# Exact value products of the second attention: 32 columns of weights, two heads issued together

## The chip, the cores and the metric

The kernel runs on one core of a Trainium2 chip. The metric is the device time of one execution in microseconds (us). The time before is 2230.96 us, the median of three runs (2228.96 to 2231.68 us).

## What is computed

Six blocks work on 8 x 512 tokens of 128 features: a feed-forward block, attention L0, the feed-forward block again, a mixture of experts, attention L1, and the mixture of experts again. The change touches attention L1 alone: 16 heads of only 8 features each, causal, with a bias that grows linearly with distance.

```python
kqv = x @ W_kqv + b_kqv
k, q, v = jnp.split(kqv, 3, axis=-1)          # each reshaped to (b, s, 16, 8)
attn = jnp.einsum('bqhd,bkhd->bhqk', q, k) * (1.0 / jnp.sqrt(jnp.float32(D)))
bias = slopes[:, None, None] * jnp.tril(rel)
bias = jnp.where(j > i, NEG_INF, bias)
attn = jax.nn.softmax(attn + bias[None], axis=-1)
y = jnp.einsum('bhqk,bkhd->bqhd', attn, v).reshape(b, s, e)
return y @ W_proj + b_proj
```

## The kernel before, in words

`narrow_attention` (L805) is attention L1. It first sets up weights and a layer norm in a block of its own (`pre`), and then runs a hand-ordered pipeline over 8 batches x 16 heads = 128 heads. Each engine has its own list of work, and semaphores tie the lists together; within an engine the order is as written. Batches 1 to 6 are a hardware loop (`Fori`), the first and the last are written out.

For each head `h` (with `n = 16*b + h`, `hh = h % 8`) TensorE does, in `batch`:

- `turn(n, p, 0)`, `turn(n, p, 1)`: seven 128x128 transposes (L1064) of the exponentials into the PSUM banks `pt`;
- `other`: at most of the heads one more piece of work: `project` (L1022 to L1024), `back`, `forth`, `out_project` or `values`; head 15 of a batch has none;
- `turn(n, p, 2)`: the last three transposes, for the first 256 queries;
- `scores(b, h + 2)`: four matmuls (L1037) whose contraction is 32 rows of `st`, one group of rows for each head;
- `mix(b, h, n)`: probabilities times values, summed into the one bank `po` over 8 heads.

The probabilities of queries 256 to 511 (`LATE` = 256) go into `mix` as a rounded part `PTh` and a rest `PTl` (both fp32r), four matmuls each (L1086). Those of queries 0 to 255 go in unsplit, as `PTf` in plain fp32: two matmuls (L1091), one over 256 columns and one over 128, which the chip runs as two records each. These are the exact products. In all of them the weights are 128 columns of `Vm[u]`. `Vm[u]` holds for each head 16 columns of values (8 rounded, 8 rest) in a field of zeros, laid out with a step of 144 columns, so that the 128 columns taken for head `hh` have its values at columns `16*hh` and zeros elsewhere; each head's sum thus falls on its own 16 rows of `po`. `stop` of the last exact product of `hh == 7` ends the sum, and `mix_ok` lets ScalarE copy `po` out (`take`).

ScalarE makes, for each head: `high` twice (`PTh`, L1199), the copy of `pt[2]` to `PTf` at every fourth head (L1227), a projection step at some heads (L1183), and four exponentials of the next head (L1192). VectorE makes `low` twice (`PTl`, L1277), the copy to `PTf` at the other heads (L1309), a projection step at some heads (L1253), and four bias-and-maximum steps (L1268) of head `h + 2`. There is one `PTf`. GpSimd fills `Vm[u]` in `spread` (L998, L1004), 4 + 4 operations of 128x64 for each half batch, once `mix_ok` says that the half before last is through. VectorE clears both `Vm` in the first block (L873).

Of the kernel before, what the change touches and what calls it, by code (L numbers as in the profile page):

```python
# [15 lines left out]
F = mybir.dt.float32  # L16
# [39 lines left out]
def program(nc, x_in, wqT, wkT, wvT, wp, bp, table, wg0, wu0, wd0,  # L56
# [3 lines left out]
    def sbuf(ctx, name, shape, dt=F):  # L60
        return ctx.enter_context(nc.sbuf_tensor(name, shape, dt))
# [21 lines left out]
    with top:  # L83
# [721 lines left out]
        def narrow_attention(tag, scale, w_kqv, b_dup, v_bias, p_full, p_dup, p_bias, pick, slope):  # L805
# [8 lines left out]


            G4, HH = 4, 8
            with ExitStack() as ctx:
                Wh = sbuf(ctx, f"{tag}Wh", [P, 2, G4, P], FR)
                Wl = sbuf(ctx, f"{tag}Wl", [P, 2, G4, P], FR)
# [4 lines left out]
                bd = sbuf(ctx, f"{tag}bd", [P, 2, G4])  # L824
                bz = sbuf(ctx, f"{tag}bz", [P, 2, G4])
                pk = sbuf(ctx, f"{tag}pk", [P, 2])
                Vm = [sbuf(ctx, f"{tag}Vm{i}", [P, QT, HH * (P + 16)], FR) for i in range(2)]


                with ExitStack() as pre:  # L830
# [112 lines left out]
                LATE = S // 2  # L943
                PTh = sbuf(ctx, f"{tag}PTh", [P, QT, S - LATE], FR)
                PTl = sbuf(ctx, f"{tag}PTl", [P, QT, S - LATE], FR)
                PTf = sbuf(ctx, f"{tag}PTf", [P, 3 * P])
                OT = sbuf(ctx, f"{tag}OT", [P, S])
                O = sbuf(ctx, f"{tag}O", [P, QT, HH, 2 * D1])
                OTn = sbuf(ctx, f"{tag}OTn", [P, S])
# [26 lines left out]
                with nc.Block() as block:  # L976
                    @block.gpsimd
                    def _(pool):
                        def copy(dst, src):


                            return nc.gpsimd.tensor_tensor(dst, src, one[:].broadcast_to([P, S]), ALU.mult)

                        def batch(b):
                            if not is_first(b):
                                pool.wait_ge(v_ok, b)
                            copy(XTc[:, 0, :], XTh[:, bass.ds(b * S, S)].bitcast(F))
                            copy(XTc[:, 1, :], XTl[:, bass.ds(b * S, S)].bitcast(F)).then_inc(xtc_ok, 1)

                        def spread(b, u):  # L990

                            if not is_first(b):
                                pool.wait_ge(mix_ok, 2 * b + u - 1)
                            if u == 0:
                                pool.wait_ge(vs_ok, b + 1)
                            to = Vm[u][:].rearrange("p j (h c) -> p j h c", h=HH)
                            for j in range(QT):
                                v = nc.gpsimd.tensor_tensor(  # L998
                                    to[:, j, :, 0:D1], Vs[:, j, u * HH:(u + 1) * HH, :],
                                    one[:].unsqueeze(2).broadcast_to([P, HH, D1]), ALU.mult)  # L1000
                            v.then_inc(vm_ok, 1)
                            pool.wait_ge(vm_ok, 4 * b + 2 * u + 1)
                            for j in range(QT):
                                v = nc.gpsimd.tensor_tensor(  # L1004
                                    to[:, j, :, D1:2 * D1], Vs[:, j, u * HH:(u + 1) * HH, :],
                                    to[:, j, :, 0:D1].bitcast(F), ALU.subtract)
                            v.then_inc(vm_ok, 1)

                        batch(0)
                        spread(0, 0)  # L1010
                        spread(0, 1)
                        with pool.Fori(1, B) as b:
                            batch(b)
                            spread(b, 0)
                            spread(b, 1)

                    @block.tensor
                    def _(pe):
# [50 lines left out]
                        def mix(b, h, n):  # L1069

                            u, hh = h // HH, h % HH
                            U = 2 * b + u
                            if hh == 0:
                                pe.wait_ge(vm_ok, 2 * U + 2)
                                if not is_first(U):
                                    pe.wait_ge(ot_ok, U)


                            for PT, ready in ((PTh, hi_ok), (PTl, lo_ok)):
                                for j in (0, 1, 2, 3) if hh == 0 and PT is PTh else (3, 2, 1, 0):  # L1080
                                    if j == 3 and not (hh == 0 and PT is PTh):
                                        pe.wait_ge(ready, 2 * n + 1)
                                    elif j in (0, 2):
                                        pe.wait_ge(ready, 2 * n + 2)
                                    at = max(LATE, j * P)
                                    nc.tensor.matmul(po[:, at:S], Vm[u][:, j, hh * P:(hh + 1) * P], PT[:, j, at - LATE:],  # L1086
                                                     start=(hh == 0 and PT is PTh and j == 0),
                                                     stop=False)
                            pe.wait_ge(full_ok[h % 2], 8 * b + h // 2 + 1)
                            for j in range(2):  # L1090
                                m = nc.tensor.matmul(po[:, j * P:LATE], Vm[u][:, j, hh * P:(hh + 1) * P].bitcast(F),  # L1091
                                                     PTf[:, 2 * j * P:(2 + j) * P], start=False,
                                                     stop=(hh == HH - 1 and j == 1))
                            if hh == HH - 1:
                                m.then_inc(mix_ok, 1)

                        def back(U):

# [80 lines left out]
                    def _(act):  # L1179
# [6 lines left out]
                        def exponentials(b, h):  # L1186
                            b, h, n = head(b, h)
                            p, u = h % 2, h // HH
                            for i in ORDER:
                                act.wait_ge(max_ok, 4 * n + ORDER.index(i) + 1)  # L1190
                                s = prob[p][:, START[i]:START[i] + (i + 1) * P]
                                nc.scalar.activation(s, s, ACT.Exp, bias=negmax[p][:, i:i + 1], scale=-1.0,  # L1192
                                                     accum_out=total[u][:, i, h % HH:h % HH + 1]).then_inc(exp_ok, 1)

                        def high(n, k):

# [20 lines left out]
                        def batch(b):  # L1217
                            for h in range(H):
                                n, hh, U = b * H + h, h % HH, 2 * b + h // HH
                                before = not is_first(U)  # L1220
                                if hh == 0 and before:
                                    take(U - 1)
                                high(n, 0)
                                high(n, 1)
                                if h % 4 == 2:
                                    act.wait_ge(t_ok, 3 * n + 3)
                                    nc.scalar.activation(PTf[:], pt[2][:, 0:3 * P], ACT.Copy).then_inc(full_ok[0], 1)  # L1227
                                if hh in (0, 1, 4, 5) and not past(b, h // G4 * G4 + G4):
                                    low(b + (h // G4 + 1) // 4, (h // G4 + 1) % 4, hh % 4)
                                if hh == 3 and before:  # L1230
                                    take_divided(U - 1)
                                if h == 7 and not past(b + 1, 0):
                                    values(b + 1)
                                if not past(b, h + 1):
                                    exponentials(b, h + 1)
# [13 lines left out]
                    def _(dve):  # L1249
# [50 lines left out]
                        def batch(b):  # L1300
                            for h in range(H):
                                n, hh, u = b * H + h, h % HH, h // HH
                                U = 2 * b + u
                                before = not is_first(U)
                                low(n, 0)
                                low(n, 1)
                                if h % 4 != 2:
                                    dve.wait_ge(t_ok, 3 * n + 3)
                                    nc.vector.tensor_copy(PTf[:], pt[2][:, 0:3 * P]).then_inc(full_ok[h % 2], 1)  # L1309
                                if hh in (0, 1, 4, 5) and not past(b, h // G4 * G4 + G4):  # L1310
                                    stack(b + (h // G4 + 1) // 4, (h // G4 + 1) % 4, hh % 4)
                                if hh == 2 and before:
                                    divide(b - 1 + u, 1 - u)
                                if hh == 6 and before:
                                    add(b - 1 + u, U - 1)
                                if not past(b, h + 2):
                                    maxima(b, h + 2)
# [542 lines left out]
```

## Time and profile before

| | |
|---|---|
| median of three runs | 2230.96 us |
| the profiled execution | 2232.74 us |
| its span, first to last instruction | 2231.0 us |
| TensorE busy, whole span | 1858.0 us (83%) |
| VectorE, ScalarE, GpSimd busy | 1350.8, 1252.8, 598.1 us |
| pipeline of attention L1 | about 1400 to 1956 us |
| in it, in 560 us: TensorE, ScalarE, VectorE busy | 556.95, 485.13, 470.78 us |
| granted TensorE clock, 1410 to 1950 us | 1.00 |

The profile lists instructions by source line. A matmul has two records: PEld, the load of its 128 or fewer weight columns, and PE, the pass of the moving columns. They overlap, and the ends of PE records are modelled, so that the distance between starts tells more than a duration. A plain fp32 matmul has two pairs of such records.

### The profile page before, as it was taken

What the parts mean: (1) busy time and instruction counts of PE and PEld (TensorE: products, weight loads), DVE (VectorE), ACT (ScalarE), POOL (GpSimd) and SP (SyncE); (2) the same over time, 40 slices, a digit from 0 to 9 for tenths busy, and PEclk for the clock granted to TensorE, in tenths of its full rate; (3) what the DMA queues carried; (4) which work ended last, traced back from release to release, by engine and by line L of the source; (5) the groups of instructions that cost most, each with busy time, mean ns of one, the idle gap of its engine ahead of it and who ended that gap; (6) DMA issues with size and microseconds to landing.
All of it is one profiled execution on the core that took longest, in us unless ns stands there. A gap on an engine that the chain in (4) does not pass through costs nothing. (4 is left out here: it accounts for less than half of the span.)

```text
span 2231.0 us, 46248 instructions
## 1 busy us (share of the span) xinstructions
PE 1858.0 (83%) x12962; PEld 1706.3 (76%) x12962; DVE 1350.8 (61%) x5539; ACT 1252.8 (56%) x3401; POOL 598.1 (27%) x814
## 2 busy tenths in 40 slices
PE   7689999999999999989425842999999999932584
PEld 5579999999999999977315841888888888821584
DVE  6655555555555555557643438788888888864342
ACT  2247667667676676653112311888888888811231
POOL 1232323222332222210363541101101010036354
PEclk9779999999999999999657975999999999965797
DMA  6300000000000000000113430000000000011343
GB/s 146 96 25 0 0 0 0 0 0 0 0 0 0 0 0 0 0 11 1 55 51 80 90 64 1 1 1 1 1 0 1 1 1 0 1 55 54 77 88 56
DMA packets 74371, 53.51 MB, mean 24 GB/s; under 512 B 6552, under 2 KB 68634, under 8 KB 73952
## 3 DMA queue, kind: packets, MB, share of 16 engines
q1 hardware_dynamic: 58656, 42.19, 7.0%
q0 software_dynamic: 15616, 10.23, 3.4%
q8 instruction: 34, 0.56, 0.1%
q14 instruction: 65, 0.53, 0.1%
HBM read 30.48 MB, written 27.70 MB: 26 GB/s over the span
## 5 line engine op out<-in xcount | busy, mean ns | idle before, releaser
L708 ACT ACTIVATE a0prob<-a0prob,a0nm 128x512 f32<-128x512 f32 (+3 forms) x512 | 286.3, 565 | 250.1 <-DVE a0nm L764 250.1
L764 DVE CUSTOM_DVE_ANT_0 a0prob<-a0ps,a0bc 128x512 f32<-128x512 f32 (+3 forms) x512 | 230.7, 485 | 265.9 <-issue 265.9
L652 PE MATMUL a0pg<-a0V,a0PT 128*128 128x128 f32 x2560 | 326.8, 275 | 0.8 <-DVE x L779 0.5
L652 PEld LDWEIGHTS a0pg<-a0V,a0PT 128*128 128x128 f32 x2560 | 316.3, 191 | 11.6 <-issue 1.2
L1192 ACT ACTIVATE a1prob<-a1prob,a1nm 128x512 f32<-128x512 f32 (+3 forms) x512 | 280.1, 553 | 1.1 <-DVE a1nm L1268 1.1
L1268 DVE CUSTOM_DVE_ANT_0 a1prob<-a1ps,a1bias 128x512 f32<-128x512 f32 (+3 forms) x512 | 222.3, 486 | 3.5 <-issue 3.4
L541 POOL TENSOR_TENSOR a0Mc<-a0Mh,one 128x128 fp32r<-128x128 f32 x128 | 51.2, 400 | 559.3 <-PE a0pg L596 554.6
L1277 DVE TENSOR_TENSOR a1PTl<-a1pt,a1PTh 128x512 fp32r<-128x512 f32 (+1 forms) x256 | 147.8, 619 | 80.5 <-ACT a1PTh L1199 80.5
L715 ACT ACTIVATE a0PT<-a0pt 128x512 f32<-128x512 f32 (+1 forms) x384 | 188.0, 524 | 13.3 <-PE a0pt L636 3.6
L636 PE MATMUL a0pt<-ident,a0prob 128*128 128x128 f32 x1280 | 181.8, 273 | 0.0
L1064 PE MATMUL a1pt<-ident,a1prob 128*128 128x128 f32 x1280 | 180.7, 274 | 0.3 <-ACT a1prob L1192 0.3
L608 PE MATMUL a0ps<-XTh,a0Gh 128*128 (+2 forms) x512 | 177.0, 346 | 1.4 <-DVE a0Gl L750 1.4
L610 PE MATMUL a0ps<-XTl,a0Gh 128*128 (+2 forms) x512 | 166.6, 325 | 0.0
L750 DVE TENSOR_TENSOR a0Gl<-a0pg,a0Gh 128x512 fp32r<-128x512 f32 x128 | 88.5, 691 | 128.7 <-ACT a0Gh L695 128.7
L609 PE MATMUL a0ps<-XTh,a0Gl 128*128 (+2 forms) x512 | 166.1, 324 | 0.0
L1064 PEld LDWEIGHTS a1pt<-ident,a1prob 128*128 128x128 f32 x1280 | 150.0, 142 | 9.4 <-ACT a1prob L1192 0.6
L1199 ACT ACTIVATE a1PTh<-a1pt 128x512 fp32r<-128x512 f32 (+1 forms) x256 | 125.5, 542 | 50.7 <-PE a1pt L1064 50.7
L636 PEld LDWEIGHTS a0pt<-ident,a0prob 128*128 128x128 f32 x1280 | 147.9, 142 | 0.0
L779 DVE SCALAR_TENSOR_TENSOR x<-a0pg,a0inv,x 128x128 f32 (+1 forms) x512 | 143.5, 343 | 5.1 <-PE a0pg L652 5.1
L998 POOL TENSOR_TENSOR a1Vm<-a1Vs,one 128x64 fp32r<-128x64 f32 x64 | 16.7, 292 | 451.5 <-PE a1po L1091 442.0
L541 POOL TENSOR_TENSOR a0bc<-a0bias,one 128x512 f32<-128x512 f32 x128 | 133.3, 1041 | 4.9 <-DVE a0nm L764 4.9
L1037 PE MATMUL a1ps<-a1st 32*128 32x512 f32 (+3 forms) x512 | 116.7, 347 | 1.7 <-DVE a1st L1253 1.7
(392 smaller groups left out, 4529.5 us busy)
## 6 DMA issues: line engine op xcount, KB each, us to landing
m1w<-in_W SPq DMA_DIRECT2D x24, 256.0 KB, 3.3
m2w<-in_W SPq DMA_DIRECT2D x24, 256.0 KB, 3.4
m1slots<-zeros SPq DMA_DIRECT2D x8, 330.0 KB, 6.6
m2slots<-zeros SPq DMA_DIRECT2D x8, 330.0 KB, 8.6
m1in<-m1slots SPq DMA_DIRECT2D x8, 330.0 KB, 3.7
m2in<-m2slots SPq DMA_DIRECT2D x8, 330.0 KB, 3.7
skew<-a0rows SPq DMA_DIRECT2D x1, 2056.0 KB, 9.7
x<-in_x SPq DMA_DIRECT2D x4, 512.0 KB, 5.9
```

Of the source, the lines that this page charges most:

```text
L541: return nc.gpsimd.tensor_tensor(dst, src, one[:].broadcast_to([P, dst.shape[-1]]), ALU.mult)
L608: nc.tensor.matmul(o, Gh[:, q], XTh[:, cols], start=True, stop=False)
L609: nc.tensor.matmul(o, Gl[:, q], XTh[:, cols], start=False, stop=False)
L610: s = nc.tensor.matmul(o, Gh[:, q], XTl[:, cols], start=False, stop=True)
L636: t = nc.tensor.transpose(pt[k % 2][:, o:o + P], prob[p][:, START[i] + j * P:START[i] + (j + 1) * P], ident[:])
L652: y = nc.tensor.matmul(o, PT[:, b], V[vp][:, j, p, :], start=(j == 0), stop=(j == i))
L708: nc.scalar.activation(s, s, ACT.Exp, bias=negmax[p][:, i:i + 1], scale=-1.0, accum_out=total[p][:, i:i + 1]).then_inc(exp_ok, 1)
L715: nc.scalar.activation(PT[:, o:o + w], pt[k % 2][:, 0:w], ACT.Copy).then_inc(tc_ok, 1)
L764: nc.vector.tensor_tensor_reduce(out=prob[p][:, START[i]:START[i] + w], in0=bank[:, at:at + w], in1=bc[p][:, S - w:S], scale=-1.0, scalar= ...
L1064: t = nc.tensor.transpose(pt[k][:, o:o + P], prob[p][:, START[i] + j * P:START[i] + (j + 1) * P], ident[:])
L1192: nc.scalar.activation(s, s, ACT.Exp, bias=negmax[p][:, i:i + 1], scale=-1.0, accum_out=total[u][:, i, h % HH:h % HH + 1]).then_inc(exp_ok, 1)
L1268: nc.vector.tensor_tensor_reduce(out=prob[p][:, START[i]:START[i] + w], in0=bank[:, at:at + w], in1=bias[:, h, S - w:S], scale=-1.0, scala ...
```

## The change

The values in `Vm[u]` move: four slots with a step of 160 columns, twice (`a` = 0 and 1), the 16 values of head `hh` at offset `16*a` of slot `hh % 4`, with `a = hh // 4`. The 128 columns taken for head `hh` now have its values at column `32*(hh % 4) + 16*(hh // 4)`, and so do the rows of `po`; `place` and `pdup` move the sums of the exponentials and the projection's rows in the same way. The fp32r products keep 128 columns. The exact products take only the 32 columns of their slot and write only 32 rows of `po`. They aren't made at even heads; at each odd head `pair` makes those of both heads, first block `j = 0` of the even and of the odd head, then block `j = 1` of both. At `hh == 7` `pair` stands between the `PTh` and the `PTl` products. `PTf` becomes two buffers. `spread` needs twice as many operations, of 128x32.

```diff
+            def place(hh):
+                return hh % 4 * 2 + hh // 4
...
-                Vm = [sbuf(ctx, f"{tag}Vm{i}", [P, QT, HH * (P + 16)], FR) for i in range(2)]
+                Vm = [sbuf(ctx, f"{tag}Vm{i}", [P, QT, 2, 4 * P + 128], FR) for i in range(2)]
...
-                PTf = sbuf(ctx, f"{tag}PTf", [P, 3 * P])
+                PTf = [sbuf(ctx, f"{tag}PTf{i}", [P, 3 * P]) for i in range(2)]
...
                             for j in range(QT):
-                                v = nc.gpsimd.tensor_tensor(
-                                    to[:, j, :, 0:D1], Vs[:, j, u * HH:(u + 1) * HH, :],
-                                    one[:].unsqueeze(2).broadcast_to([P, HH, D1]), ALU.mult)
+                                for a in range(2):
+                                    h = u * HH + a * G4
+                                    to = Vm[u][:, j, a, 0:4 * (P + 32)].rearrange("p (h c) -> p h c", c=P + 32)
+                                    v = nc.gpsimd.tensor_tensor(
+                                        to[:, :, a * 16:a * 16 + D1], Vs[:, j, h:h + G4, :],
+                                        one[:].unsqueeze(2).broadcast_to([P, G4, D1]), ALU.mult)
...
+                            def pair():
+
+                                for g in (h - 1, h):
+                                    pe.wait_ge(full_ok[g % 2], 8 * b + g // 2 + 1)
+                                for j in range(2):
+                                    for g in (hh - 1, hh):
+                                        at = g % 4 * (P + 32)
+                                        nc.tensor.matmul(po[g % 4 * 32:g % 4 * 32 + 32, j * P:LATE],
+                                                         Vm[u][:, j, g // 4, at:at + 32].bitcast(F),
+                                                         PTf[g % 2][:, 2 * j * P:(2 + j) * P], start=False, stop=False)
+
                             for PT, ready in ((PTh, hi_ok), (PTl, lo_ok)):
+                                if hh == HH - 1 and PT is PTl:
+                                    pair()
...
-                            pe.wait_ge(full_ok[h % 2], 8 * b + h // 2 + 1)
-                            for j in range(2):
-                                m = nc.tensor.matmul(po[:, j * P:LATE], Vm[u][:, j, hh * P:(hh + 1) * P].bitcast(F),
-                                                     PTf[:, 2 * j * P:(2 + j) * P], start=False,
-                                                     stop=(hh == HH - 1 and j == 1))
                             if hh == HH - 1:
                                 m.then_inc(mix_ok, 1)
+                            elif h % 2 == 1:
+                                pair()
...
-                                    nc.vector.tensor_copy(PTf[:], pt[2][:, 0:3 * P]).then_inc(full_ok[h % 2], 1)
+                                    nc.vector.tensor_copy(PTf[h % 2][:], pt[2][:, 0:3 * P]).then_inc(full_ok[h % 2], 1)
```

## Rows read from the trace of the kernel before

**Rows 1.** The page: busy time by engine, and TensorE in 40 slices (tenths).

```profile
PE 1858.0 (83%) x12962; PEld 1706.3 (76%) x12962; DVE 1350.8 (61%) x5539; ACT 1252.8 (56%) x3401; POOL 598.1 (27%) x814
PE   7689999999999999989425842999999999932584
```

**Rows 2.** Stretches of 100 us: busy us of each engine, then the granted clock.

```profile
1700.00:1800.00 100.00, 99.93 (x697) 88.81 (x697) 84.51 (x336) 87.13 (x254) 8.61 (x26) 1.00 0.00 0
```

**Rows 3.** Waits, 1400 to 1960 us: who for whom, us, times, longest.

```profile
DVE a1PTl L1277 <- ACT a1PTh L1199: 80.5, 123, 2.4
ACT a1PTh L1199 <- PE a1pt L1064: 50.7, 112, 1.9
PEld a1ps L1037 <- issue: 21.0, 126, 0.2
```

**Rows 4.** Groups by line and shape, 1400 to 1960 us: busy us, mean ns, idle before.

```profile
L1091 PEld LDWEIGHTS a1po<-a1PTf,a1Vm 128*128 128x128 f32 x512 | 87.6, 189 | 7.0
L1091 PE MATMUL a1po<-a1PTf,a1Vm 128*128 128x256 f32 x256 | 76.6, 381 | 0.0
L1091 PE MATMUL a1po<-a1PTf,a1Vm 128*128 128x128 f32 x256 | 49.1, 274 | 0.0
```

**Rows 5.** Timeline of TensorE, end of head 8: start us, us, what, count.

```profile
1508.53 0.28 PE L1086 MATMUL a1po<-a1PTl,a1Vm 128*128 128x256 f32 x1
...
1508.65 0.38 PE L1091 MATMUL a1po<-a1PTf,a1Vm 128*128 128x256 f32 x1
...
1508.86 0.49 PE L1091 MATMUL a1po<-a1PTf,a1Vm 128*128 128x256 f32 x2
...
1509.08 0.38 PE L1091 MATMUL a1po<-a1PTf,a1Vm 128*128 128x128 f32 x2
...
1509.30 0.27 PE L1064 MATMUL a1pt<-ident,a1prob 128*128 128x128 f32 x1
```

**Rows 6.** Timeline of TensorE, head 8: transposes, 32-row scores, 128-row products.

```profile
1506.48 0.38 PE L1064 MATMUL a1pt<-ident,a1prob 128*128 128x128 f32 x2
...
1506.79 0.18 PEld L1037 LDWEIGHTS a1ps<-a1st 32*128 32x128 f32 x1 [0.17 <-issue]
...
1506.90 0.18 PEld L1037 LDWEIGHTS a1ps<-a1st 32*128 32x128 f32 x1
...
1507.36 0.33 PE L1037 MATMUL a1ps<-a1st 32*128 32x256 f32 x1
...
1507.62 0.19 PEld L1086 LDWEIGHTS a1po<-a1PTh,a1Vm 128*128 128x128 f32 x1
...
1507.85 0.30 PEld L1086 LDWEIGHTS a1po<-a1PTh,a1Vm 128*128 128x128 f32 x2
```

**Rows 7.** Timeline of head 15 of a batch: the copy to PTf and the products.

```profile
1747.44 0.53 PEld L1086 LDWEIGHTS a1po<-a1PTh,a1Vm 128*128 128x128 f32 x4
...
1747.76 0.55 DVE L1309 COPY a1PTf<-a1pt 128x384 f32<-128x384 f32 x1
...
1747.89 0.53 PEld L1086 LDWEIGHTS a1po<-a1PTl,a1Vm 128*128 128x128 f32 x4
```

**Rows 8.** Timeline around the start of head 9: ScalarE and VectorE.

```profile
1508.94 0.50 ACT L1192 ACTIVATE a1prob<-a1prob,a1nm 128x256 f32<-128x256 f32 x1
...
1509.93 0.98 ACT L1199 ACTIVATE a1PTh<-a1pt 128x512 fp32r<-128x512 f32 x2 [0.41 <-PE a1pt L1064]
```

**Rows 9.** Timeline of GpSimd's first spread and the first products.

```profile
1399.24 1.04 POOL L998 TENSOR_TENSOR a1Vm<-a1Vs,one 128x64 fp32r<-128x64 f32 x4 [9.55 <-ACT a1Vs L1207]
...
1400.36 1.15 POOL L1004 TENSOR_TENSOR a1Vm<-a1Vs,a1Vm 128x64 fp32r<-128x64 f32 x4
...
1404.27 0.54 PEld L1086 LDWEIGHTS a1po<-a1PTh,a1Vm 128*128 128x128 f32 x4
```

**Rows 10.** Timeline of VectorE in the first block of the attention.

```profile
1334.16 3.90 DVE L873 MEMSET a1Vm<- 128x4608 f32 x1 [0.91 <-issue]
1340.00 0.23 DVE L875 COPY a1bvx<-a1bv 128x128 f32<-128x128 f32 x1 [1.94 <-DMA a1row<-in_bproj]
```

More of the change, by code:

```diff
@@ L995, in spread @@
                                 pool.wait_ge(vs_ok, b + 1)
-                            to = Vm[u][:].rearrange("p j (h c) -> p j h c", h=HH)
                             for j in range(QT):
-                                v = nc.gpsimd.tensor_tensor(
-                                    to[:, j, :, 0:D1], Vs[:, j, u * HH:(u + 1) * HH, :],
-                                    one[:].unsqueeze(2).broadcast_to([P, HH, D1]), ALU.mult)
+                                for a in range(2):
[4 more added lines that the diff above has]
+                                        one[:].unsqueeze(2).broadcast_to([P, G4, D1]), ALU.mult)
                             v.then_inc(vm_ok, 1)
@@ L1003, in spread @@
                             for j in range(QT):
-                                v = nc.gpsimd.tensor_tensor(
-                                    to[:, j, :, D1:2 * D1], Vs[:, j, u * HH:(u + 1) * HH, :],
-                                    to[:, j, :, 0:D1].bitcast(F), ALU.subtract)
+                                for a in range(2):
+                                    h = u * HH + a * G4
+                                    to = Vm[u][:, j, a, 0:4 * (P + 32)].rearrange("p (h c) -> p h c", c=P + 32)
+                                    v = nc.gpsimd.tensor_tensor(
+                                        to[:, :, a * 16 + D1:a * 16 + 2 * D1], Vs[:, j, h:h + G4, :],
+                                        to[:, :, a * 16:a * 16 + D1].bitcast(F), ALU.subtract)
                             v.then_inc(vm_ok, 1)
@@ L1085, in mix @@
                                     at = max(LATE, j * P)
-                                    nc.tensor.matmul(po[:, at:S], Vm[u][:, j, hh * P:(hh + 1) * P], PT[:, j, at - LATE:],
-                                                     start=(hh == 0 and PT is PTh and j == 0),
-                                                     stop=False)
-                            pe.wait_ge(full_ok[h % 2], 8 * b + h // 2 + 1)
-                            for j in range(2):
-                                m = nc.tensor.matmul(po[:, j * P:LATE], Vm[u][:, j, hh * P:(hh + 1) * P].bitcast(F),
-                                                     PTf[:, 2 * j * P:(2 + j) * P], start=False,
-                                                     stop=(hh == HH - 1 and j == 1))
+                                    m = nc.tensor.matmul(po[:, at:S], Vm[u][:, j, hh // 4, hh % 4 * P:(hh % 4 + 1) * P],
+                                                         PT[:, j, at - LATE:],
+                                                         start=(hh == 0 and PT is PTh and j == 0),
+                                                         stop=(hh == HH - 1 and PT is PTl and j == 0))
                             if hh == HH - 1:
                                 m.then_inc(mix_ok, 1)
+                            elif h % 2 == 1:
+                                pair()
                         def back(U):
@@ L1192, in exponentials @@
                                 nc.scalar.activation(s, s, ACT.Exp, bias=negmax[p][:, i:i + 1], scale=-1.0,
-                                                     accum_out=total[u][:, i, h % HH:h % HH + 1]).then_inc(exp_ok, 1)
+                                                     accum_out=total[u][:, i, place(h % HH):place(h % HH) + 1]).then_inc(exp_ok, 1)
                         def high(n, k):
@@ L1226, in batch @@
                                     act.wait_ge(t_ok, 3 * n + 3)
-                                    nc.scalar.activation(PTf[:], pt[2][:, 0:3 * P], ACT.Copy).then_inc(full_ok[0], 1)
+                                    nc.scalar.activation(PTf[0][:], pt[2][:, 0:3 * P], ACT.Copy).then_inc(full_ok[0], 1)
                                 if hh in (0, 1, 4, 5) and not past(b, h // G4 * G4 + G4):
@@ L1838 @@
         "wproj": a["L1_attn_W_proj"],
-        "pdup": np.broadcast_to(a["L1_attn_W_proj"].reshape(2, 8, 1, D1, C), (2, 8, 2, D1, C)).reshape(
-            2, P, C).transpose(1, 0, 2),
+        "pdup": np.broadcast_to(a["L1_attn_W_proj"].reshape(2, 2, 4, 1, D1, C).transpose(0, 2, 1, 3, 4, 5),
+                                (2, 4, 2, 2, D1, C)).reshape(2, P, C).transpose(1, 0, 2),
         "bproj": a["L1_attn_b_proj"].reshape(1, C),
```

## The prediction

> **What bounds the kernel now.** I read the page first: TensorE is busy for 83% of the span, far ahead of the others, and the slices show two long stretches at 9 tenths; the second is attention L1 [rows 1]. The table of stretches then says that inside it TensorE is busy 99.93 us of 100 at a granted clock of 1.00, its 2.4 GHz level, while VectorE has 84.5 and ScalarE 87.1 [rows 2]. The waits say who waits for whom: ScalarE's `high` waits 50.7 us for transposes and VectorE's `low` waits 80.5 us behind `high`, over 128 heads, 0.40 and 0.63 us each [rows 3]. Both are fed by TensorE, and TensorE waits for neither. So in this stage every nanosecond of TensorE's in-order list is on the path, until a gain eats the 0.40 us per head that ScalarE has left.
>
> The touched products are 512 pairs of records [rows 4]. The timeline of one head gives their true pace, start to start: 1508.65, 1508.86, 1509.08 for the two passes over 256 columns, then two passes over 128 until the next transpose at 1509.30: 0.21 + 0.22 + 0.22 = 0.65 us a head [rows 5]. Over 128 heads that is 83 us, 3.7% of the kernel. A pass over 256 columns takes 0.215, one over 128 takes 0.107: time goes by the moving columns, and the weight load (0.11 us apart for 128 columns, [rows 6]) lies beside them. Hence the first result: **a narrower load saves nothing by itself**. 32 columns stream no faster than 128. What can save is only that two heads' products run in the array at the same time, and what can cost is the change of the array's shape.
>
> **Overlap of the two heads.** No row here shows two products at once; the 32-row scores of one head all use the same rows. So the price is bounded from both sides: a pair takes 2 x 0.645 = 1.29 us if the products run one after another, and 0.645 us if they run wholly side by side. The order that is written allows less than the latter. Each product is two passes, and the two passes of one head use the same columns, so the second must follow the first. TensorE starts things in order. Then, in us: even head 0 to 0.215 and 0.215 to 0.43; the odd head's first pass may start beside the even head's second, at 0.215, and its second ends at 0.645. Block j = 1: even head 0.43 to 0.645, odd head 0.645 to 0.86. A pair takes 0.86 us and saves 0.43. I take this value, as nothing is shared between the two (other columns of the array, other rows of `po`, other `PTf`), and it also stays near the fastest pace that rows show for load plus pass (0.11 us x 8 = 0.88). 64 pairs save 64 x 0.43 = 27.5 us; the ends are 0 and 41.3 us.
>
> The Trainium skill ("TensorE: Matmul & The Clock Gate", Measured speedup vs the span model) gives 2.38x for three products of 32 columns on different column groups. As an estimate, two would then gain 1.59x, a pair 0.81 us, 31 us in all. No run here shows it yet.
>
> **The change of shape.** The trace has one such change in each head: full-array transposes, then scores on 32 rows, then full-array products [rows 6]. The last transpose starts at about 1506.59 (two, 0.11 apart, from 1506.48). The next load would follow within 0.11, but comes at 1506.79, after 0.17 us in which the load unit waits for nothing shown; this happens in 126 of 128 heads, 21.0 us in all [rows 3]. On the way back the last scores pass (256 columns, 0.107 us of streaming) starts at 1507.36 and the next load at 1507.62, 0.26 later. So both ways the next load waits until about 0.15 us after the last column went in; inside a shape the load lies beside the pass before. After the change this comes twice in each pair. Way in: last `PTl` pass, load 0.26 later, a quarter of 0.11 for 32 columns, first pass at 0.29 where it now comes at 0.12 (1508.53 to 1508.65, [rows 5]): +0.17. Way out: last pass over 128 columns, load 0.107 + 0.15 = 0.26 later, 0.11 for 128 columns, next pass at 0.37 where it now comes after 0.11: +0.26. Together 0.43 us a pair, 27.5 us over 64. At `hh == 7` it is the same, between `PTh` and `PTl`. The lower end is 0: the row is of a change in rows, and this is one in columns. I take the upper, the only rows near it.
>
> The Trainium skill ("TensorEngine Tiling (Array Packing)", Key Properties) says that changing the tiling mode drains TensorE, and so speaks against this change. For rows the trace agrees, by the 0.17 us above; for columns no run here shows it yet.
>
> **The rest.** At `hh == 7` the pair now needs the odd head's `PTf` already between the two groups. Head 7 has `values` before it and is covered. Head 15 has nothing: its copy ends at 1748.31, while the `PTl` loads, whose place the pair takes, begin at 1747.89 [rows 7]; with the way in the pair could load at about 1748.03 and waits 0.3 us. What is queued behind is `PTl` and the next head's transposes, all on the path: 8 x 0.3 = 2.5 us. At even heads the transposes of the next head come 0.65 us earlier. Their first ones need exponentials that are long there; `high` starts at 1509.93 after a wait of 0.41, the exponentials before it being done by about 1509.5 [rows 8], so ScalarE then lags by some 0.2 us; `low` and `PTl` pass that on only where `other` is missing, and the longer odd head lets it catch up. Nothing for it; without this cover up to 0.2 x 64 = 13 us. The second `PTf` frees nothing that anyone waits for now. GpSimd's 16 operations of 128x32 in place of 8 of 128x64 (1.04 + 1.15 us, [rows 9]) cost at most twice that, 4.4 us: the first spread ends by 1403.7, before 1404.27 when the first product loads; later ones have half a batch. The two clears grow from 4608 to 5120 columns, 3.90 x 0.11 = 0.43 us each; behind them VectorE waits 1.94 us for a DMA [rows 10], which takes the 0.87. Copies by ScalarE and VectorE keep their sizes.
>
> **Sum.** 2232.7 (profiled execution) - 27.5 + 27.5 + 2.5 = 2235.2; the profiled execution is 1.8 above the median of 2230.96, so 2233.5 us as a median. The gain of running two heads together and the price of two changes of shape are of one size, and no row fixes either well.
>
> **Rivals.**
> 1. No overlap, the shape's price paid: 2231 + 27.5 + 2.5 = 2261 us. This is the slower side, on TensorE in `pair`: it decides as soon as a pair takes over 0.86 us. For it: no row shows overlap, and plain fp32 is two passes with their own loads. Against: nothing shared.
> 2. Overlap in turns, and no price for a change in columns: 2231 - 27.5 + 2.5 = 2206 us. For it: all 128 rows stay in use, and sums leave where they did. Against: the only change of shape in the trace costs, both ways.
> 3. Whole overlap (0.645 a pair), price paid: 2231 - 41.3 + 27.5 + 2.5 = 2220 us. Against: the two passes of a head use the same columns, and starts are in order. The skill's tiling page (same section) has different tiles load and multiply in parallel, which is the rule for this rival; the trace neither shows nor denies it.
> 4. The change doesn't do what it says: no overlap and no price, so 83 us stay 83 us: 2231 + 2.5 = 2233.5 us, the forecast's time by another way.
>
> **How the numbers follow.** Chances: forecast 0.41, rivals 0.20, 0.22, 0.07, 0.10. The likeliest time is 2233.5. Its own range, with half of each term's doubt, is 2222 to 2243. The range for 8 in 10 cuts the two outer cases about in half (0.20 and 0.22, so some 0.2 left out): 2206 to 2261. About 0.2%, 4.5 us, can be told from no change. Faster: rival 2, rival 3 and a fifth of the forecast, 0.37. Within: two fifths of the forecast and most of rival 4, 0.26. Slower: rival 1 and two fifths of the forecast, 0.37.
>
> **What would show it.** In the changed kernel's timeline the odd head's first pass should start with the even head's second, and from the first pass of a pair to its last 0.75 us (0.65 if side by side, 1.18 if in a row). The first load of a pair should stand 0.26 us after the last full pass with some 0.1 of idle put to "issue", and so should the next full load. Even heads should be 0.65 us shorter, odd ones longer by 0.2 + 0.43. At head 15 the pair's first load should wait for VectorE's copy. The prediction is wrong if either the overlap or the price of the shape is missing alone, or if ScalarE's `high`, early at odd heads, begins to hold up `low` and the products.

## The result and the profile after

| | before | after |
|---|---|---|
| median of three runs | 2230.96 us | 2210.75 us (2209.37 to 2211.03) |
| ratio, 95% interval | | 0.991 (0.9887 to 0.9932) |
| the same kernel again, beside seven runs of before | 2232.94 us | 2213.6 us, 0.9915 (0.9899 to 0.9932) |
| span of the profiled execution | 2231.0 us | 2207.6 us |

The change is 0.9% faster: 20 us. The forecast was 2233.5 us with 2206 to 2261 for the range; the time lies in the range, near rival 2 (2206 us), but on the other side of no change than the forecast's sum.

First the stretches of attention L1 in the changed kernel (us; busy of TensorE, its weight loads, VectorE, ScalarE, GpSimd, with counts; then the granted clock), which answer to [rows 2]:

```profile
1600.00:1700.00 100.00, 99.77 (x725) 83.20 (x725) 87.97 (x347) 89.14 (x261) 14.04 (x52) 1.00 0.00 1
1700.00:1800.00 100.00, 99.67 (x721) 82.57 (x720) 87.37 (x347) 89.62 (x266) 12.04 (x50) 1.00 0.00 0
```

TensorE still sets the pace at the same clock of 1.00, and gets through 721 passes in 100 us where it got through 697. VectorE and ScalarE are each 2.5 to 3 points busier, with the same work in less time. The waits that answer to [rows 3]:

```profile
DVE a1PTl L1298 <- ACT a1PTh L1220: 64.3, 78, 2.4
ACT a1PTh L1220 <- PE a1pt L1074: 34.2, 49, 1.9
PEld a1ps L1047 <- issue: 17.7, 106, 0.2
PEld a1pt L1074 <- issue: 10.9, 51, 0.3
```

ScalarE's spare time at the transposes has gone from 50.7 to 34.2 us and is now found at 49 heads only, since at odd heads it comes late. A new row stands at the bottom: the transposes' loads wait for nothing shown, 51 times. In 45 of them the load is the first after a pair and the engine is idle for 0.20 us: that is the way out of the narrow shape. The other 6 are at head 15. The exact products themselves (line, shape, count, then busy us, mean ns, idle before), against [rows 4]:

```profile
L1096 PE MATMUL a1po<-a1PTf,a1Vm 128*32 128x256 f32 x256 | 40.0, 390 | 1.9 <-DVE a1PTf L1330 1.2
L1096 PE MATMUL a1po<-a1PTf,a1Vm 128*32 128x128 f32 x256 | 25.1, 273 | 0.0
L1096 PEld LDWEIGHTS a1po<-a1PTf,a1Vm 128*32 128x32 f32 x512 | 24.9, 109 | 23.0 <-issue 3.5
```

As many passes as before, 512, take 65 us of TensorE and not 126 (modelled ends and all), with hardly another mean length. So they run in twos. One pair, in the timeline of TensorE and of its loads at head 9 of a batch:

```profile
1506.79 0.63 PE L1109 MATMUL a1po<-a1PTl,a1Vm 128*128 128x128 f32 x4
1507.34 0.84 PE L1096 MATMUL a1po<-a1PTf,a1Vm 128*32 128x256 f32 x8
1508.12 0.66 PE L1074 MATMUL a1pt<-ident,a1prob 128*128 128x128 f32 x4
...
1508.11 0.53 PEld L1074 LDWEIGHTS a1pt<-ident,a1prob 128*128 128x128 f32 x5 [0.20 <-issue]
```

and, of narrower windows, single records of it:

```profile
1507.13 0.28 PE L1109 MATMUL a1po<-a1PTl,a1Vm 128*128 128x256 f32 x1
...
1507.34 0.41 PE L1096 MATMUL a1po<-a1PTf,a1Vm 128*32 128x256 f32 x2
...
1507.58 0.50 PE L1096 MATMUL a1po<-a1PTf,a1Vm 128*32 128x256 f32 x4
1507.80 0.12 PEld L1096 LDWEIGHTS a1po<-a1PTf,a1Vm 128*32 128x32 f32 x2
...
1508.17 0.25 PEld L1074 LDWEIGHTS a1pt<-ident,a1prob 128*128 128x128 f32 x2
...
1508.28 0.49 PE L1074 MATMUL a1pt<-ident,a1prob 128*128 128x128 f32 x3
```

Eight passes fit between 1507.34 and the next full load at 1508.11. The first row of the narrow kind is two passes at once, both begun at 1507.34; the next two begin at 1507.58, two more at about 1507.80 (their successors' loads start then). The first step is 0.24 us and not 0.215: the first weight load, 0.02 us, stands in it. From first pass to last is 0.57 us; with 0.107 for the last pass and without those 0.02 the body is 0.65 us, what one head took before [rows 5]. The way in: the last `PTl` pass starts at 1507.13 and the first narrow load stands 0.21 later. Way out: a narrow group's record ends 0.27 us after its last pass starts, so that pass starts at 1507.34 + 0.84 - 0.27 = 1507.91, and the next full load comes 0.20 later; the load after that follows within 0.06, so the first transpose's load takes as long before its pass can go on. A whole excursion, measured from the last `PTl` pass (1507.13) to the second transpose (1508.28) and less the 0.12 and 0.11 us that these two steps would take without it, costs 0.92 us: 0.645 of body and 0.28 for both changes of shape. Of the 0.28, the way in has 0.12 (0.21 to the load and 0.02 of load, less the step of 0.12) and the way out 0.16 (0.20 to the load and 0.06 of load, less 0.107 of streaming).

### The profile page after: what moved, and what is told of

It is laid out like the page before. It is cut to its first block and busy times, and to the rows that moved or that the text cites. A ratio compares the mean times of both kernels' runs of the same rounds, so it can differ in the third digit from the quotient of the medians.

```text
span 2207.6 us, 46392 instructions
## 1 busy us (share of the span) xinstructions
PE 1833.0 (83%) x12962; PEld 1654.1 (75%) x12962; DVE 1347.3 (61%) x5539; ACT 1243.1 (56%) x3401; POOL 616.9 (28%) x942
## 5 line engine op out<-in xcount | busy, mean ns | idle before, releaser
L1074 PE MATMUL a1pt<-ident,a1prob 128*128 128x128 f32 x1280 | 185.3, 276 | 1.6 <-ACT a1prob L1213 0.9
L1220 ACT ACTIVATE a1PTh<-a1pt 128x512 fp32r<-128x512 f32 (+1 forms) x256 | 123.7, 535 | 34.2 <-PE a1pt L1074 34.2
L1005 POOL TENSOR_TENSOR a1Vm<-a1Vs,one 128x32 fp32r<-128x32 f32 x128 | 26.0, 240 | 415.3 <-PE a1po L1109 405.8
```

The lines of the kernel that those rows point to most:

```text
L1074: t = nc.tensor.transpose(pt[k][:, o:o + P], prob[p][:, START[i] + j * P:START[i] + (j + 1) * P], ident[:])
```

## The experiments

All kernels start from the changed one. Times are medians; each is compared with the kernel before on the same chip (2232.5 to 2233.2 us).

**1. Full width.** What does pairing alone do?

```diff
-   nc.tensor.matmul(po[g % 4 * 32:g % 4 * 32 + 32, j * P:LATE], Vm[u][:, j, g // 4, at:at + 32].bitcast(F), ...
+   nc.tensor.matmul(po[:, j * P:LATE], Vm[u][:, j, g // 4, g % 4 * P:(g % 4 + 1) * P].bitcast(F), ...
```

> The changed kernel, but the products of a pair load 128 columns again and write all rows of po; grouping by pairs, the two PTf and the order stay. Theory (the gain is that products in different columns run side by side, less the price of the change of shape): no overlap, no change of shape, so the time of the kernel before plus some 2.5 us for head 15's later copy, 2231 to 2235 us. Rival (the gain comes from grouping by pairs and the second PTf): 2211 us.

Measured: 2239.8 us, 1.003 of before (1.0018 to 1.0041). Pairing and a second `PTf` bring nothing; all of the gain is in the narrow shape. The time is above the 2231 to 2235 expected. By the starts of the transposes in the two timelines, heads 14 and 15 together take 8.98 us against 8.32, which is 5 us over 8 batches; the same place costs more than the 2.5 us that was put down. Its waits, 1400 to 1900 us, have two rows for it:

```profile
PEld a1pt L1074 <- issue: 2.5, 8, 0.3
PEld a1po L1095 <- issue: 2.2, 7, 0.4
```

At head 15 of a batch the pair's first load waits for VectorE's copy to `PTf` (the second row), and the last transposes wait for ScalarE's exponentials (six of the eight in the first row), each some 0.3 us. Neither has to do with the narrow shape.

**2. Head after head.** Are the turns needed?

```diff
-   for j in range(2):
-       for g in (hh - 1, hh):
+   for g in (hh - 1, hh):
+       for j in range(2):
```

> The changed kernel, but a pair issues both products of the even head first, then both of the odd head. If TensorE starts passes strictly in order of issue, the odd head's first pass can only stand beside the even head's last one (0.107 us), a pair takes 1.18 us in place of the 0.645 seen, 64 x 0.54 = 34 us more: about 2245 us. If passes for other columns may start ahead of waiting ones, the pair stays at 0.65 us: 2211 us.

Measured: 2212.5 us, 0.9908 (0.9891 to 0.9924). Its timeline:

```profile
1511.26 0.85 PE L1096 MATMUL a1po<-a1PTf,a1Vm 128*32 128x256 f32 x8
1512.04 0.33 PE L1074 MATMUL a1pt<-ident,a1prob 128*128 128x128 f32 x1
```

and, of narrower windows:

```profile
1511.26 0.63 PE L1096 MATMUL a1po<-a1PTf,a1Vm 128*32 128x256 f32 x4
...
1511.72 0.39 PE L1096 MATMUL a1po<-a1PTf,a1Vm 128*32 128x128 f32 x4
```

0.85 us against 0.84. All four passes over 256 columns start before the four over 128, though the even head's two short ones are issued before the odd head's two long ones. The odd head's first pass starts although three passes of the even head are issued before it and still wait. TensorE does not start passes strictly in order when their columns differ, and the order within the pair is free.

**3. The same columns.** Is it the number of columns or that they differ? The two heads of a pair share a slot (`place` is the identity again, the slot is `hh // 2`, the offset `16 * (hh % 2)`):

```diff
-   at = g % 4 * (P + 32)
+   at = g // 2 * (P + 32)
-   nc.tensor.matmul(po[g % 4 * 32:g % 4 * 32 + 32, ...], Vm[u][:, j, g // 4, at:at + 32].bitcast(F), ...
+   nc.tensor.matmul(po[g // 2 * 32:g // 2 * 32 + 32, ...], Vm[u][:, j, g % 2, at:at + 32].bitcast(F), ...
```

> The changed kernel, but the layout puts the two heads of a pair into the same 32 columns (16 each), everything else as it is: pairs, order, 32-column loads, changes of shape. Theory (different columns are what lets them run side by side): 1.29 us in place of 0.645 for a pair, 64 x 0.645 = 41 us more: about 2252 us. Rival (any two products of 32 columns overlap): 2211 us.

Measured: 2253.4 us, 1.009 (1.0073 to 1.0107).

```profile
1509.93 1.49 PE L1096 MATMUL a1po<-a1PTf,a1Vm 128*32 128x256 f32 x8
1511.34 0.33 PE L1109 MATMUL a1po<-a1PTl,a1Vm 128*128 128x128 f32 x1
```

1.49 us for the same eight records: 0.65 more, and 64 x 0.65 = 41 us is the difference to the changed kernel. Narrow products overlap only in different columns. (The same columns of the array are here also the same rows of `po`; the two are not told apart.) Against experiment 1, which has neither overlap nor a change of shape, it is 13.6 us slower: 0.21 us a pair for the two changes by the kernels' times, where the timeline gave 0.28.

**4. Alone.** Each head makes its narrow products without a partner:

```diff
-   for g in (hh - 1, hh):
+   for g in (hh,):
-   elif h % 2 == 1:
+   else:
        pair()
```

> The changed kernel, but each head makes its own 32-column products after its own fp32r products, with no partner. If the two passes seen to start 7 ns apart are those of two heads: 128 x (0.645 + 0.275 for two changes of shape) = 118 us in place of 64 x 0.92 = 59 us, so about 2270 us. If they are the two passes of one head: body 0.32 us each, 128 x 0.60 = 76 us, about 2228 us.

Measured: 2268.6 us, 1.016 (1.014 to 1.018). A group of one head is as long as one of two:

```profile
1508.66 0.84 PE L1096 MATMUL a1po<-a1PTf,a1Vm 128*32 128x256 f32 x4
1509.43 0.73 PE L1109 MATMUL a1po<-a1PTl,a1Vm 128*128 128x128 f32 x4
...
1509.54 0.19 PEld L1109 LDWEIGHTS a1po<-a1PTl,a1Vm 128*128 128x128 f32 x1
```

Four records in 0.84 us. So the two passes of one head don't overlap, the second head is free, and the narrow load itself saves nothing: 128 times two changes of shape cost 35.8 us over the kernel before, 0.28 us each time (two runs of this kernel). The last row is the second load of the `PTl` products, 0.11 after the first: a product's load of 128 columns is uncovered for longer than a transpose's.

**5. Twice.** Does the price belong to the shape or to the product?

```diff
-   for j in range(2):
+   for j in (0, 0, 1, 1):
```

> The changed kernel with each pair's products issued twice in the same order of turns (so the exact part is summed twice and the output is not the reference's). If the price of 0.275 us lies in the two changes of shape alone, this adds 64 x 0.645 = 41 us: 2252 us. If each product has a price of its own, it adds up to 64 x 0.92 = 59 us: 2270 us.

Measured: 2253.9 us, 43 us over the changed kernel as first timed, 40 over its second timing. Twice the passes add the body alone; the price belongs to the change of shape.

**6. Four heads.** Does it go on to four groups of columns? (The index of `PTf` becomes `g % 4` and `h % 4` with it.)

```diff
-   PTf = [... for i in range(2)]
+   PTf = [... for i in range(4)]
-   for g in (hh - 1, hh):
+   for g in range(hh - 3, hh + 1):
-   elif h % 2 == 1:
+   elif h % 4 == 3:
        pair()
```

> The changed kernel with four PTf, and the exact products of four heads made together at every fourth head, in turns, into the four groups of 32 columns. If four run side by side as two do: 32 x 0.92 = 29 us in place of 59, at best 2181 us, and up to some 10 us more where ScalarE (now 89% busy in this stage) and VectorE become late: 2181 to 2192. If only two can run at a time: 32 x (1.29 + 0.275) = 50 us, so 2202 us.

Measured: 2185.9 us, 0.9786 (0.9768 to 0.9803).

```profile
1511.26 0.86 PE L1096 MATMUL a1po<-a1PTf,a1Vm 128*32 128x256 f32 x16
1512.05 0.33 PE L1074 MATMUL a1pt<-ident,a1prob 128*128 128x128 f32 x1
```

Sixteen records in 0.86 us. Four products cost what one cost.

**7. Four heads, 64 columns.** The same with 64 columns and rows for each product, two heads to a half, in turns between the halves (order `hh - 3, hh - 1, hh - 2, hh`):

> The four-head version, but each exact product loads 64 columns and writes 64 rows of po, so that two heads share a half of the array (issued in turns between the halves). If what counts is only that the columns differ: two run at a time, a body of 1.29 us for four heads in place of 0.645, 32 x 0.645 = 21 us more than 2185.9: 2206 us. If products of 64 columns don't run side by side: a body of 2.58 us, 62 us more: 2248 us.

Measured: 2206.0 us, 0.988 (0.9865 to 0.9895).

```profile
1514.84 1.52 PE L1097 MATMUL a1po<-a1PTf,a1Vm 128*64 128x256 f32 x16
...
1515.10 0.39 PE L1097 MATMUL a1po<-a1PTf,a1Vm 128*64 128x256 f32 x2
```

1.52 us: two at a time. The second two passes start 0.26 after the first two, so that 0.05 us of the first load of 64 columns shows. Halves overlap as quarters do; the columns taken set how many fit.

**8. Left out.** The exact products are gone, with all waits and copies kept; the keys' part in queries 0 to 255 is missing and `po` is cleared once.

> The changed kernel with the exact products left out (the contribution of the keys to queries 0 to 255 is missing, po is cleared once by VectorE); all waits and copies stay. If a pair costs TensorE 0.92 us all told (0.645 body, 0.275 for two changes of shape) and nothing else becomes the bound: 64 x 0.92 = 59 us less, 2152 us. If ScalarE (447 us busy of 500 in this stage of the changed kernel) takes over, the stage can't fall below its own work, some 472 us of 527, and the time ends up between: 2155 to 2165 us.

Measured: 2169.4 us, 0.9714 (0.9697 to 0.973): 41 to 44 us less than the changed kernel, not the 59 of the clean sum and less even than the 46 to 56 allowed. A stretch of it:

```profile
1700.00:1800.00 100.00, 98.88 (x681) 85.06 (x681) 94.49 (x380) 95.03 (x285) 14.04 (x52) 1.00 0.00 1
```

ScalarE and VectorE are at 95 and 94.5 of 100 us, and TensorE still at 98.9: by these shares the two set part of the pace, and some of what TensorE would save is lost; which wait holds how much was not taken apart. With the copies and waits as they are, about 2169 us is the floor of what cheaper exact products can give.

**9. The group after the rest.** In the four-head version the last group of a half comes after the `PTl` products (and then signals `mix_ok`):

> The four-head version, but at the last head of each half the exact products come after the PTl products, where VectorE's copy to PTf has long landed, and not before them. If the group waits for that copy at head 15 (0.2 us by the trace, 8 times), this saves 1.6 us: 2184 us. If the wait is only moved to the PTl products or elsewhere: 2186 us as the four-head version.

Measured: 2183.2 us, 0.978 (0.9764 to 0.9797), where 2184 was expected; the intervals of experiments 6 and 9 overlap, so the 2.6 us are not shown by the times. That the wait went is shown: the waits of the four-head version, 1400 to 1900 us, have the row

```profile
PEld a1po L1096 <- issue: 2.5, 8, 0.4
```

and those of this one have no row for the loads of its exact products. In the changed kernel the wait is plain at head 15:

```profile
1732.75 0.28 PE L1109 MATMUL a1po<-a1PTh,a1Vm 128*128 128x256 f32 x1
...
1732.45 0.55 DVE L1330 COPY a1PTf<-a1pt 128x384 f32<-128x384 f32 x1
1733.11 0.61 PEld L1096 LDWEIGHTS a1po<-a1PTf,a1Vm 128*32 128x32 f32 x8 [0.29 <-issue]
1733.92 0.53 PEld L1109 LDWEIGHTS a1po<-a1PTl,a1Vm 128*128 128x128 f32 x4 [0.20 <-issue]
```

The copy ends at 1733.00 and the pair loads at 1733.11, 0.36 after the last `PTh` pass began (1732.75) where the way in takes 0.21. With 0.03 more until the group's last pass that is 0.2 us.

**10. Eight heads.** All exact products of a half in one group (two heads to a slot, so two rounds of four):

> Eight PTf, and the exact products of all eight heads made together at every eighth head; two heads share a group of 32 columns, so that the body is 1.29 us for eight, as in two groups of four, and only 16 x 0.275 = 4.4 us of changes of shape are saved against the four-head version (2185.9 us). If TensorE still sets the pace: 2181 us. If the seven short heads in a row (3.7 us each) fall below what ScalarE and VectorE need per head (3.5 to 3.9 us) and the long eighth doesn't give it back: 2186 to 2192 us.

Measured: 2179.9 us, 0.9761 (0.9745 to 0.9777), 6.0 us less than the four-head version, where 4.4 us of shape were to be saved; the two intervals just overlap. VectorE and ScalarE are at 93 and 94 of 100 us and still keep up.

**11. Eight heads, after the rest.** Experiments 9 and 10 together:

> The eight-head version with the exact products after the PTl products of the last head (both steps that gained before, together). Against 2180 us: the wait for the copy at head 15 goes (0.2 us, 8 times), 2178 us, if VectorE and ScalarE, now 92% and 93% busy in this stage, allow it; else 2180 us.

Measured: 2177.7 us, 0.9748 (0.9734 to 0.9761), the fastest complete kernel of the study: 55 us below the kernel before and 33 to 36 below the change. Against experiment 10 alone it is not told apart.

The changed kernel itself was run again with experiments 8 to 10:

> The changed kernel itself, on the same chip as the three others: 2209 to 2213 us, 0.990 to 0.992 of the kernel before.

Measured: 2213.6 us, as the table at the top has it.

## Why the prediction was wrong

In outline the mechanism was right: the narrow load saves nothing by itself (experiment 4), the gain is overlap in different columns (experiment 3), the price is two changes of shape a pair (experiments 4 and 5). Two terms of the sum were mis-sized, both to the same side, and they had been written as equal, so that the sum came out at no change. The mechanism is that of rival 3 (whole overlap, price paid: 2220 us, chance 0.07) with a smaller price.

- **The overlap: 0.43 us a pair taken, 0.645 measured.** The step that failed is "TensorE starts things in order". From it followed that in the written order of turns the odd head's first pass waits for the even head's second. The trace shows both heads' first passes begun together, and experiment 2 shows that the order of issue doesn't matter, 2212.5 against 2210.75 to 2213.6 us. 64 x 0.215 = 13.8 us. The second reason, a fastest pace of 0.11 us for load and pass, was no limit either: experiment 6 starts sixteen loads and passes in a 0.86 us group, 0.05 each. That pace is one of 128-column loads. The body sits at rival 3's end, which had 0.07.
- **The change of shape: 0.43 us a pair taken, 0.28 measured.** The failed step is the 0.26 us from the last scores pass to the next load [rows 6], read as 0.107 of streaming and 0.15 of emptying. The start of that pass's record, 1507.36, is not when its streaming began, for its weights were still being loaded:

```profile
1507.30 0.18 PEld L1037 LDWEIGHTS a1ps<-a1st 32*128 32x128 f32 x1
...
1508.08 0.19 PEld L1086 LDWEIGHTS a1po<-a1PTl,a1Vm 128*128 128x128 f32 x1
...
1508.13 0.56 PE L1086 MATMUL a1po<-a1PTl,a1Vm 128*128 128x128 f32 x3
```

  With 0.11 us for a load of 128 columns the streaming would begin at 1507.41 and end at 1507.52, and 0.10 is left, not 0.15. (The other two rows show such an early record at the first `PTl` product of the same head, with no change of shape near.) The way in of the same rows already said so: the last transpose starts at 1506.59, streams for 0.107, and the next load stands at 1506.79, 0.09 later. The ways in and out of the narrow shape have the same 0.10: 0.21 and 0.20 less 0.107 of streaming. The second part of the failed step is the load on the way out: 0.11 was taken, and the transposes' load costs 0.06. So the way in measured 0.12 where 0.17 was taken, the way out 0.16 where 0.26 was. 64 x 0.155 = 9.9 us. A change in columns costs as one in rows does, so rival 2, whose time came nearest, was wrong in its reason.
- **Together** 13.8 + 9.9 = 23.7 us: 2233.5 - 23.7 = 2209.8 us, against 2210.75 (2213.6 at the second timing). So near a hit is in part luck: the smaller terms below were off by 2 to 3 us each and nearly cancel.
- **Head 15.** A wait of 0.3 us for VectorE's copy was forecast, and 0.2 came (experiment 9). Not foreseen: its last transposes now wait 0.27 us for the exponentials of ScalarE, which the short head 14 before leaves late:

```profile
1730.99 0.31 PEld L1074 LDWEIGHTS a1pt<-ident,a1prob 128*128 128x128 f32 x3 [0.33 <-issue]
```

  The two waits take 3.7 us in 8 batches, not 2.5. By the starts of the transposes heads 14 and 15 go from 8.32 to 8.53 us, where an ordinary pair of heads gets 0.38 shorter: 4.7 us in 8 batches, of which 1 us has no cause shown. The same shortening gives back as much at heads 0 and 1 of a batch, which go from about 9.16 to 8.34 us, 0.4 more than an ordinary pair. Before, VectorE's `low` at head 0 began 1.0 us later after the transposes than at head 8, and the products behind it came late.
- **The cover for the rest held.** At odd heads `high` starts 0.1 us later after its transposes than at even ones, and `PTl` isn't held up; GpSimd, the clears and the DMA behind them don't show.
- **What the Trainium skill says.** By the Trainium skill ("TensorEngine Tiling (Array Packing)", Key Properties) a change of the tiling mode drains TensorE: the trace agrees, for columns too, with 0.10 us of emptying each way. From the 2.38x that the Trainium skill ("TensorE: Matmul & The Clock Gate", Measured speedup vs the span model) has for three products of 32 columns, with 512 moving columns, the estimate for two was 1.59x. The trace has 2.0x for two (0.84 us with one head or two) and nearly 4x for four (0.86 us): the measurement decides. By the same page of the Trainium skill (The mechanism) matmuls start and end strictly in order. That doesn't hold for experiment 2, whose passes in other columns start ahead of waiting ones.

The chances (faster 0.37, within 0.26, slower 0.37) said little, and rightly so given what the rows could tell. What could have moved them is a second look at [rows 6]: the way in has 0.09 us of emptying, and the way back was read as 0.15. The overlap stands in no row of the kernel before, so only a trial could size it.

## What to carry to other kernels

If a product has 32 or 64 columns of weights, its pass takes no less time, but others in different columns run beside it for nothing: gather as many as fill the 128 before leaving the full shape, and make the excursions few, since each costs about 0.28 us whatever is in it (0.21 to 0.28 by the kernels' times). The order inside a pair was free. When TensorE gets faster, look at how busy the next engines are and leave products out once: here that gave the floor (2169 us), and the best version reached four fifths of the way to it from the change (2178 us).

## What the runs showed of the hardware

- Passes in different groups of columns start nearly together (a group of sixteen takes 0.86 us, one of four 0.84) and run at full speed side by side, two, four, or two of 64 columns; these were plain fp32 products, with two passes each. In the same columns they queue (1.49 us for eight passes).
- TensorE starts a pass ahead of three that were issued before it, if its columns are free (group of 0.85 against 0.84 us, kernel 2212.5 against 2213.6 us).
- A change of the array's shape costs 0.09 to 0.10 us of emptying each way, in rows and in columns alike, plus the next weight load, which nothing covers: 0.11 us for 128 columns of a product (experiment 4), 0.06 for a transpose's, 0.05 for 64 columns (experiment 7), 0.02 for 32.
- The start of a pass's record can stand before its weights are in: 0.06 us after the load's own start at the last scores pass, and as much at a `PTl` product with no change of shape near (1508.08 and 1508.13). Where the pass before is too short to cover the load, a distance between starts is then not the time of streaming.
